# Values in batches, keys ahead in halves, and constant products in a lead-in, in a fused transformer kernel on eight cores

## What was changed

In the first attention the value products of a pair are made in three batches: tiles 0 to 4 after the scores of tile 6, tiles 5 to 8 after those of tile 10, and tiles 9 to 12 after the scores of tile 2 of the next pair. Their probabilities live in eight buffers (four of them over weights that are loaded later), counted on across pairs. The column sums come after the last batch, in another bank, with an accumulator for even and one for odd pairs, and GpSimd makes ten additions a pair and VectorE the last two. The first half of the keys is made one pair further ahead, at tile 10, and the second half at tile 1. The maxima stand at other tiles. The constants come in ten pieces over two buffers, and the gate weights and row parameters are loaded after the last pair. In the second attention the value products are batched by tiles 0 to 3, 4 to 7 and 8 to 12, the shifts come at tile 10 instead of 12, and each part of the lead-in is followed by one product of constants into a score bank.

```diff
 LEAD = 5
-MAX_AT = {5: (0,), 6: (1, 2), 7: (3,), 8: (4, 5), 9: (6,), 10: (7,)}
+CROSS_PV_AT = {2: (8, KT), 6: (0, 4), 10: (4, 8)}
+LEAD_WARM = 1
+SHIFT_AT = 10
+MAX_AT = {1: (0,), 3: (1,), 4: (2,), 5: (3,), 6: (4,), 7: (5,), 8: (6,), 9: (7,)}
+PV_LEFT = 9
+PV_AT = {6: (0, 5), 10: (5, PV_LEFT)}
+V_AT = (6, 7, 8, 9)
+POOL_ADDS = KT - 3
+MAX_FIRST = {4: (0,), 5: (1, 2), 6: (3,), 7: (4,), 8: (5,), 9: (6,), 10: (7,)}
+TURN = 10
 
...
         wmT = sb("w_mem_t", [P, 2, D])
         wg = sb("w_gate", [P, 2, 2 * DC, D])
         wo = sb("w_o", [P, PAIRS, D])
-        craw_const = place("const_r_raw", [P, N_R, P], F32, [top[0] - 4 * (2 * DC * M + 2 * D + 4 * DC * D + PAIRS * D)])
+        craw_const = place("const_r_raw", [P, 2, 4, P], F32, [top[0] - 4 * (2 * DC * M + 2 * D + 4 * DC * D + PAIRS * D)])
+        probx = place("probs_more", [P, 4, 512], F32, [top[0] - 4 * (4 * DC * D + PAIRS * D)])
...
         base = top[0]
...
+        def key_bank(i, j):
+
+            return X[(i + j) % 2]
+
+        def max_x(i, n):
+
+            return X[(i + max(0, n - 1)) % 2]
+
...
-        def summed(kt):
-
-            return max(1, kt)
-
-        def vector_adds(p):
-
-            return (KT - 2, KT - 1) if p < PAIRS - 1 else tuple(range(2, KT, 2))
+            c = V_AT.index(kt) + (VS if p % 2 else 0)
+            return (p // 2 + 1, c) if c < (VT if p % 2 else VS) else None
+
+        def pslot(n):
+
+            return prob[:, n % 8] if n % 8 < 4 else probx[:, n % 8 - 4]
+
+        def pool_adds(p):
+
+            return POOL_ADDS if p < PAIRS - 1 else 4
+
+        def sum_of(p):
+
+            return (acc_odd if p % 2 else acc)[:, 0]
+
+        def wait_summed(eng, p, kt):
+
+            n = pool_adds(p)
+            if kt <= n:
+                eng.wait_ge(pool_added.handle, pool_added.at(p, max(1, kt)))
+            else:
+                eng.wait_ge(dve_added.handle, dve_added.at(p, kt - n))
 
         W1, T1 = (NT, P), (0, OWN)
...
             def pair(p):
 
-                i = p
-                for n, kt in enumerate(range(1, KT)):
-                    if kt in vector_adds(p):
-                        continue
+                i, total = p, sum_of(p)
+                for kt in range(1, pool_adds(p) + 1):
                     pool.wait_ge(p_exp.handle, p_exp.at(i, kt + 1))
-                    if n == 0:
-                        pool.wait_ge(sum_mm.handle, sum_mm.at(i, 0))
-                        pool.tensor_tensor(acc[:, 0], prob[:, 0], prob[:, 1], ALU.add).then_inc(prob_added.handle, 1)
+                    if kt == 1:
+                        if p >= 2:
+                            pool.wait_ge(sum_mm.handle, sum_mm.at(i - 2))
+                        pool.tensor_tensor(total, pslot(KT * p), pslot(KT * p + 1), ALU.add).then_inc(pool_added.handle, 1)
                     else:
-                        pool.wait_ge(prob_added.handle, prob_added.at(i, n))
-                        pool.tensor_tensor(acc[:, 0], acc[:, 0], prob[:, kt % 4], ALU.add).then_inc(prob_added.handle, 1)
-                    if kt in (1, 2) and p < PAIRS - 1:
-                        keys(i + 1, 1 - p % 2, kt - 1)
+                        pool.wait_ge(pool_added.handle, pool_added.at(i, kt - 1))
+                        pool.tensor_tensor(total, total, pslot(KT * p + kt), ALU.add).then_inc(pool_added.handle, 1)
+                    if kt == 1 and p == 0:
+                        keys(1, 1, 0)
+                    if kt == 2 and p < PAIRS - 1:
+                        keys(i + 1, 1 - p % 2, 1)
+                if p < PAIRS - 2:
+                    keys(i + 2, p % 2, 0)
 
...
                 def probs(kt):
 
+                    n = KT * p + kt
                     act.wait_ge(st_mm.handle, st_mm.at(i, kt + 1))
-                    if kt < 4:
-                        act.wait_ge(pv_mm.handle, pv_mm.at(i, 0))
-                        act.wait_ge(prob_added.handle, prob_added.at(i, 0))
-                    else:
-                        act.wait_ge(pv_mm.handle, pv_mm.at(i, kt - 3))
-                        act.wait_ge(prob_added.handle, prob_added.at(i, summed(kt - 4)))
-                    act.activation(prob[:, kt % 4], ST[kt % 2][:], ACT.Exp, scale=HD0 ** -0.5).then_inc(p_exp.handle, 1)
-
+                    if n >= 8:
+                        before, k = divmod(n - 8, KT)
+                        act.wait_ge(pv_mm.handle, pv_mm.at(before, k + 1))
+                        wait_summed(act, before, k)
+                    act.activation(pslot(n), ST[n % 2][:], ACT.Exp, scale=HD0 ** -0.5).then_inc(p_exp.handle, 1)
+
+                j, side = i + 1, 1 - p % 2
+                more = p < PAIRS - 1
                 for kt in range(KT):
                     probs(kt)
-                    if p < PAIRS - 1:
-                        if kt == 1:
-                            queries(i + 1, 1 - p % 2)
-                        if kt == 1:
-                            keys(i + 1, 1 - p % 2, 0)
-                        if kt == 2:
...
+                        if kt == (TURN if p else TURN + 1) and p < PAIRS - 2:
+                            keys(i + 2, p % 2, 0)
+                    if kt == 3 and p:
...
+            def attention_out(p):
+
+                act.wait_ge(pv_mm.handle, pv_mm.at(p))
                 act.activation(attn[:, p], PV[:, 0:NT], ACT.Copy).then_inc(pv_out.handle, 1)
 
             for p in range(PAIRS):
                 pair(p)
+            attention_out(PAIRS - 1)
 
             for j in range(2):
                 act.wait_ge(ff1_mm.handle, ff1_mm.at(0, j + 1))
...
                     act.wait_ge(sc_mm.handle, sc_mm.at(0, n + 1))
                     act.wait_ge(pvc_mm.handle, pvc_mm.at(0, max(0, n - 7)))
                     act.activation(slot(n), st_bank(n), ACT.Exp, scale=float(HC2) ** -0.5).then_inc(pc_exp.handle, 1)
-                    if gr and k == 1:
+                    if gr and k == 3:
                         cross_out(gr - 1)
                     if gr < 2 and k == 5:
...
             def prep_k(i, s, j, first=False):
 
+                if j == 0:
+                    pe.wait_ge(w_split.handle, w_split.at(i))
+                if i == 1 and j == 0:
+                    pe.wait_ge(side_rows.handle, side_rows.at(0))
                 if first:
                     pe.wait_ge(cth_ready.handle, cth_ready.at(0, j + 1))
+                else:
+                    pe.wait_ge(max_read.handle, max_read.at(i - 1, 7 + j))
                 for n, (w, x) in enumerate(((whi, cth), (wlo, cth), (whi, ctl))):
                     if first and n == 2:
                         pe.wait_ge(ctl_ready.handle, ctl_ready.at(0, j + 1))
                     for ch in range(2):
                         o = j * HALF + ch * QUART
-                        last = mm(X[j][:, ch * 512:ch * 512 + QUART], w[s][:, 2], x[:, o:o + QUART], n == 0, n == 2)
+                        last = mm(key_bank(i, j)[:, ch * 512:ch * 512 + QUART], w[s][:, 2], x[:, o:o + QUART], n == 0, n == 2)
                 last.then_inc(k_mm.handle, 1)
 
...
+                    last = mm(max_x(i, n)[:, ch * 512:ch * 512 + QUART], t["qx"][:, h, qt * P:(qt + 1) * P],
                               t["kh1"][:, h, o:o + QUART])
                 last.then_inc(max_mm.handle, 1)
 
...
             def sums(i):
 
-                pe.wait_ge(pv_out.handle, pv_out.at(i))
-                pe.wait_ge(prob_added.handle, prob_added.at(i))
+                wait_summed(pe, i, KT - 1)
                 for h in range(2):
-                    m = mm(PV[64 * h:64 * h + 64, NT:2 * NT], ones[:, 0:64], acc[:, 0, h * NT:(h + 1) * NT])
+                    m = mm(MI[64 * h:64 * h + 64, NT:2 * NT], ones[:, 0:64], sum_of(i)[:, h * NT:(h + 1) * NT])
                 m.then_inc(sum_mm.handle, 1)
+
+            def pv(p, kt):
+
+                pe.wait_ge(p_exp.handle, p_exp.at(p, kt + 1))
+                if kt == 0:
+                    pe.wait_ge(pv_out.handle, pv_out.at(p, 0))
+                    pe.wait_ge(v_read.handle, v_read.at(p // 2))
+                for h in range(2):
+                    r, c = slice(64 * h, 64 * h + 64), p % 2 * P + 64 * h
+                    m = mm(PV[r, 0:NT], par[p // 2 % 2]["v"][:, kt, c:c + 64], pslot(KT * p + kt)[:, h * NT:(h + 1) * NT], kt == 0, kt == KT - 1)
+                m.then_inc(pv_mm.handle, 1)
...
                 def scores(kt):
 
-                    pe.wait_ge(p_exp.handle, p_exp.at(i, max(0, kt - 1)))
+                    n = KT * p + kt
+                    if n >= 2:
+                        before, k = divmod(n - 2, KT)
+                        pe.wait_ge(p_exp.handle, p_exp.at(before, k + 1))
                     k = slice(kt * P, (kt + 1) * P)
                     for h in range(2):
-                        o = ST[kt % 2][:, h * NT:(h + 1) * NT]
+                        o = ST[n % 2][:, h * NT:(h + 1) * NT]
                         mm(o, t["kst"][:, h, k], t["qst"][:, h], True, False)
                         m = mm(o, t["kh1"][:, h, k], t["q2"][:, h], False, True)
```

(191 more changed lines are left out.)

60 lines of the change are left out of this document (29 added, 31 removed).

## What the kernel has to compute

```python
# first attention: 16 heads of 64, context of 1601 rows, 256 tokens
qn = layernorm(x, ln_q_g, ln_q_b)
q = qn @ Wq * scale
k, v = jnp.split(media @ Wkv, 2, axis=-1)
sim = jnp.einsum('bhid,bhjd->bhij', q, k)
sim = jnp.where(media_mask[:, None, None, :], sim, neg_inf)
attn = jax.nn.softmax(sim, axis=-1)
out = jnp.einsum('bhij,bhjd->bhid', attn, v)
x = x + jnp.tanh(attn_gate) * (out_as_rows @ Wo)
...
# second attention: 16 heads of 8, the same context
cq = heads(ci @ cq_w, NH, CHD)
ck, cv = jnp.split(encoder_outputs @ ckv_w, 2, axis=-1)
cctx = sdpa(cq, heads(ck), heads(cv), causal=False)
hidden_states = hidden_states + cctx @ cdense_w
```

## The kernel as it stood

| what | before |
|---|---|
| time, median of 3 runs | 475.64 us (475.03, 475.64 and 484.79) |
| profiled execution | span 484.0 us, beside a highest time of 484.79 us |
| spans of its cores | 471.1 to 484.0 us |
| mean granted clock, cores 0 to 3 / 4 to 7 (medians) | 0.947 / 0.902 |
| PE, DVE, ACT, POOL busy | 433.1, 260.8, 218.6, 163.3 us |
| the same from 143 to 186 us (first attention) | 42.95, 30.00, 27.47, 30.52 us, clock 1.00 |
| the same from 365 to 400 us (second attention) | 34.56, 24.42, 20.34, 0.00 us, clock 0.77 |
| exponential of the first attention, `probs` | 104 of 597 ns |
| reduction of a maximum, first / second attention | 64 of 1022 ns / 48 of 688 ns |
| addition to `prob_sums` on GpSimd | 68 of 1281 ns |
| reciprocal `recip_sum` (in the chain of waits) | 1.77 us |
| gate weights, from issue to landing | 11.7 us |

### Its profile

One profiled execution on the slowest core, in us unless ns is written; L12 is line 12 of the kernel. 1 busy time (PEld: TensorE's weight loads), 2 busy tenths in 40 slices (PEclk: granted clock), 3 DMA queues, 4 the chain that ended last, 5 costly groups with the idle time before them and its releaser, 6 DMA issues.

```text
span 484.0 us, 6981 instructions; the slowest of 8 cores (471.1 to 484.0 us)
## 1 busy us (share of the span) xinstructions
PE 433.1 (89%) x2730; PEld 313.9 (65%) x2730; DVE 260.8 (54%) x404; ACT 218.6 (45%) x403; POOL 163.3 (34%) x154
## 2 busy tenths in 40 slices
PE   0589999999999999989897899999879999989693
PEld 0576676667666766656684779888655454459592
DVE  3866677766777676852403234344639655154313
ACT  2537575766666665545011134406313666741110
POOL 1898848483939293944220012200100000000000
PEclk9869999999999999999987688888876888999969
DMA  7950000100000250040280000000065000000000
GB/s 196 229 199 30 2 16 1 28 0 18 2 16 1 55 180 1 1 142 35 76 282 1 0 0 1 0 1 1 1 205 187 1 0 1 1 2 2 0 1 11
DMA packets 5937, 23.34 MB, mean 48 GB/s; under 512 B 1040, under 2 KB 3088, under 8 KB 4752
## 3 DMA queue, kind: packets, MB, share of 16 engines
q1 hardware_dynamic: 5904, 22.89, 15.5%
HBM read 22.76 MB, written 0.13 MB: 47 GB/s over the span
## 4 chain that ended last, share of the span: by engine, by line
PE 81%; DVE 10%; ACT 3%; DMA 2%; issue 1%; POOL 1%; SPq 1%; ACTq 0%; POOLq 0%; DVEq 0%
PE x L880 25%; PE st L880 24%; PE pv L880 23%; PE mi L880 8%; DMA mask_ints<-in_mask 2%; DVE max_cross L1822 1%; DVE prob_sums L1798 1%; DVE max_parts L1698 1%; PE x L1003 1%; POOL rstd_work L558 1%; DVE recip_sum L1718 1%; ACT cq_blocks L842 1%; DVE bn_stats L1614 0%; DVE k_hi_lo L1472 0%; DVE max_parts L1525 0%
## 5 line engine op out<-in xcount | busy, mean ns | idle before, releaser
L573 POOL TENSOR_TENSOR prob_sums<-prob_sums,probs 128x512 f32<-128x512 f32 x68 | 87.1, 1281 | 19.4 <-ACT probs L701 14.1
L701 ACT ACTIVATE probs<-st 128x512 f32<-128x512 f32 x104 | 60.6, 597 | 54.9 <-PE st L880 50.5
L1525 DVE TENSOR_REDUCE max_parts<-x 128x1 f32<-128x832 f32 x64 | 64.0, 1022 | 27.8 <-PE x L880 27.6
L880 PE MATMUL pv<-probs,v 128*64 128x256 f32 x416 | 64.3, 401 | 1.4 <-DVE recip_sum L1632 1.4
L880 PE MATMUL st<-q_hi_hi,k_hi_lo 128*128 128x256 f32 x208 | 62.7, 326 | 1.1 <-ACT sin_t L678 1.0
L880 PEld LDWEIGHTS st<-q_hi_hi,k_hi_lo 128*128 128x128 f32 x208 | 39.0, 188 | 35.7 <-issue 26.2
L558 POOL TENSOR_TENSOR rstd_work<-rstd_work 128x2 f32<-128x2 f32 x6 | 4.2, 696 | 158.7 <-DVE rstd_work L1469 158.7
L880 PE MATMUL st<-q_lo_shift,k_hi_rows 128*128 128x256 f32 x208 | 53.5, 281 | 0.0
L1822 DVE TENSOR_REDUCE max_cross<-x 128x1 f32<-128x512 f32 x48 | 31.6, 688 | 16.8 <-PE x L880 16.8
L880 PEld LDWEIGHTS st<-q_lo_shift,k_hi_rows 128*128 128x128 f32 x208 | 39.3, 189 | 0.0
L880 PEld LDWEIGHTS pv<-probs,v 128*64 128x64 f32 x416 | 22.0, 135 | 23.2 <-issue 10.4
(11 more groups left out here) (282 smaller groups left out, 896.4 us busy)
## 6 DMA issues: line engine op xcount, KB each, us to landing
w_gate_up<-in_wgu SPq DMA_DIRECT2D x1, 3072.0 KB, 13.8
const_r_raw<-in_const_r SPq DMA_DIRECT2D x1, 2432.0 KB, 12.8
w_ff<-in_w SPq DMA_DIRECT2D x2, 1024.0 KB, 8.2
w_qk<-in_wqk SPq DMA_DIRECT2D x1, 2048.0 KB, 12.2
w_pair<-in_w SPq DMA_DIRECT2D x8, 192.0 KB, 3.2
w_down<-in_wdn SPq DMA_DIRECT2D x1, 1536.0 KB, 18.5
w_o<-in_wo SPq DMA_DIRECT2D x1, 1024.0 KB, 7.9
w_gate<-in_wg SPq DMA_DIRECT2D x1, 1024.0 KB, 11.7
```

The lines of the kernel that those rows point to most:

```text
L573: pool.tensor_tensor(acc[:, 0], acc[:, 0], prob[:, kt % 4], ALU.add).then_inc(prob_added.handle, 1)
L701: act.activation(prob[:, kt % 4], ST[kt % 2][:], ACT.Exp, scale=HD0 ** -0.5).then_inc(p_exp.handle, 1)
L880: return pe.matmul(out, lhsT, rhs, start=start, stop=stop, skip_group_check=True)
L1525: dve.tensor_reduce(mxs[:, qt, h, half:half + 1], X[n % 2][:].rearrange("p (c n) -> p c n", c=2)[:, :, 0:QUART], AX.XY, ALU.max).then_inc( ...
```

## Timing with the edit

New time over old: 0.9547, so faster.

| what | before | after |
|---|---|---|
| median of all runs | 475.33 us (474.85 to 484.79, 4 runs) | 459.20 us (452.93 to 466.50, 4 runs) |
| profiled execution: its own time, span | span 484.0 us | 453.97 us, span 452.2 us |
| ratio after / before | | 0.9547, interval 0.9523 to 0.9571 |

The changed kernel is faster: 475.33 times 0.9547 is 453.8 us, 21.5 us less.

What follows compares the result with a forecast made beforehand. TensorE was taken to bound both attentions, so the order of its products counts: 475.6 - 24 (first attention) - 12 (second attention) + 10 (waits) = 450 us, range 438 to 465.

Steps and rivals of the forecast that it cites:

- The price of a border: TensorE, passing between value and score products: about 0.33 us a block in the first attention, 0.3 us estimated in the second.
- the step that failed: First attention: blocks a pair fall from about 12 to three, saving 3.0 us a pair, 24 us over eight pairs.
- new waits: 10 us given back for TensorE waiting on VectorE's maxima and normalisation, on adds for the sums, and on ScalarE's exponentials.
- The second attention: Blocks of value products fall from 52 to 12: 40 times 0.3 us saves 12 us.
- The constant products: Second attention's lead-in: 18 products run beside maxima of 0.69 us that bound it, costing about nothing.
- The loads: Gate weights, asked for at the first attention's end, land in 11.7 us, by estimate before their layer wants them.

## Looking back

### Why the prediction was right in direction and near in size

**Main cause.** The kernel became 21.5 us faster (predicted 25.6 us, in range) because TensorE, which bounds both attentions, goes back and forth between score products (fp32r, 128 outputs wide) and value products (fp32, 64 or 32 wide) less often. With nothing but the value products of the first attention spread over the tiles again, from 3 blocks a pair to 9, five middle pairs took 122.1 us instead of 114.9 and the kernel 463.5 instead of 453 us. With only those of the second attention spread, from 3 blocks a group to 9, that stretch took 44.7 instead of 39.2 us.

**The price of a border: right by rows, smaller in net.** A border is the passage from scores to a block of value products and back. The prediction read about 0.33 us a block in the first attention from starts of records, and guessed 0.3 us for the second from rows at a granted clock of 0.81. Summed over five middle pairs, the gaps at the borders come to 0.34 us a block, as read. Yet with the blocks spread out again each one more cost only 7.2 / 30 = 0.24 us in the first attention and 5.5 / 23 = 0.24 us in the second, since other gaps of TensorE are larger with the batches (5.5 against 2.1 us in those five pairs). This net price is the one to multiply by. Single extra products in the second attention showed what makes a border: an fp32 product 64 or 32 outputs wide between scores holds them up for 0.36 or 0.34 us, the same product 128 wide for 0.14 us (0.17 at most), and an fp32r product for 0.05 to 0.06 us at 128 and at 64 wide alike. The Trainium skill, TensorEngine Tiling (Array Packing), Key Properties, says that a change of tiling mode drains TensorE. If a product 64 or 32 outputs wide counts as another mode, the fp32 products agree with it, narrow 0.34 to 0.36 us against wide 0.14 us; the fp32r product at 64 wide, 0.06 us, does not show it.

**The first attention: the step that failed.** Nine borders less in each of eight pairs were to bring 24 us, less most of 10 us for new waits. The stretch became only 10.3 us shorter on core 0 and 8.2 us on core 1. For the steady pairs the reckoning held: 3.0 us of borders less 10 / 8 = 1.25 us of waits (all ten taken as the first attention's) is 1.75 us a pair, and five middle pairs became 9.5 us shorter, 1.9 us each. By the starts of records (an estimate) the gaps at their borders shrank by 16 us and the others grew by 6 us. What failed is that the sum took all eight pairs for steady ones: eight times 1.9 would be 15 us, and pair 0 took back most of what is lacking. In the pairs after it the marked waits of PE come to only 3.3 us, where before there were none. Waits of PE from 66 to 200 us, changed kernel (core 3):

```profile
PE st L939 <- POOL k_hi_rows L525: 1.5, 5, 0.3
PE mi L1015 <- DVE neg_max L1618: 1.0, 1, 1.0
PE x L939 <- DVE max_parts L1612: 0.8, 3, 0.4
```

Pair 0 has no pair ahead of it: from its shift products to the next ones it took 26.6 us on the quick cores, against 24.35 us before, although it now ends its count one tile earlier (the products for half the keys of pair 2, 1.1 us, stand there instead). There the batches leave TensorE without value products in tiles 0 to 5 and the keys in halves put the third maximum behind VectorE's low parts. Timeline of PE in pair 0, changed kernel (core 2):

```profile
44.79 0.39 PE L939 MATMUL st<-q_hi_hi,k_hi_lo 128*128 128x256 f32 x1 [0.94 <-ACT probs L750]
...
47.35 0.65 PE L939 MATMUL x<-k_hi_rows,q_hi 128*128 128x416 f32 x2 [0.60 <-DVE max_parts L1612]
49.53 0.62 PE L939 MATMUL x<-k_hi_rows,q_hi 128*128 128x416 f32 x2 [1.53 <-DVE k_hi_lo L1554]
```

Making the value products of pair 0 in smaller portions from tile 3 on took 0.9 us off it and left the 1.5 us wait. With the batches spread in every pair, value products still start at tile 5, and pair 0 was no shorter: up to the query products of pair 1 it took 29.5 us, against 28.5 us. So less than half of its loss comes of the late value products; that the rest comes of the other reordering is argued and not shown. Which part of it, keys in halves or the extra half for pair 2, was not tried alone.

**A cost not foreseen: the clock after those waits.** On four of the eight cores pair 0 lasted not 26.6 but 28.5 to 29.6 us. On three of them the clock was still full when its waits began; on the slowest (29.6 us) it had been low at the start of the pair too (0.63 from 38 to 42 us). Windows of core 0 and of core 1 of the changed kernel; columns: window, PE, PEld, DVE, ACT and POOL busy us with counts, granted clock, DMA share, GB/s:

```profile
46.00:51.00 5.00, 3.14 (x20) 2.17 (x22) 4.92 (x6) 2.84 (x6) 4.60 (x4) 1.00 0.00 0
51.00:56.00 5.00, 5.00 (x40) 3.90 (x37) 1.37 (x3) 2.52 (x6) 2.94 (x3) 1.00 0.01 2
```

```profile
46.00:51.00 5.00, 2.92 (x12) 2.11 (x14) 4.63 (x6) 2.90 (x6) 4.54 (x4) 0.83 0.00 0
51.00:56.00 5.00, 5.00 (x34) 3.32 (x33) 1.03 (x2) 0.93 (x2) 2.07 (x2) 0.83 0.00 0
```

PE is busy for only about 3 of 5 us in both, and on core 1 the clock stood at 1.2 instead of 2.4 GHz for part of both stretches (mean 0.83). Before, PE was busy for 4.98 of those 5 us and the clock stayed at 1.00. The slowest core sets the time, so the waits of pair 0 cost about 2 us more than their length. The Trainium skill, TensorE: Matmul & The Clock Gate, What's actually happening, has the clock go by how busy the engine has recently been. The window of core 1 agrees; core 0 was about as little busy and kept its clock, so busy time in these windows does not by itself tell which core falls.

**The second attention: right in size by luck.** Twelve us were expected of 40 blocks; the stretch became 12.3 us shorter. Its blocks went from 50 by the trace (the last three tiles already stood together) to 12, and 38 x 0.24 is 9.1 us. Two things that the prediction did not price brought about 2.2 us: before, the first five products of this stretch still ran at 1.2 GHz (2.1 us, 1.2 us after), and with the shifts at tile 12 PE then waited for the query blocks, 1.3 us in all. About 1 us stays open. Timelines of PE before, cores 1 and 0:

```profile
360.72 0.63 PE L880 MATMUL st<-cq_blocks,ck_stack 128*128 128x512 f32 x1
361.14 0.63 PE L880 MATMUL x<-ck_stack,cq_blocks 128*128 128x512 f32 x1
```

```profile
374.10 0.49 PE L880 MATMUL st<-cq_blocks,ck_stack 128*128 128x512 f32 x1 [0.36 <-ACT cq_blocks L842]
```

**The constant products: predicted at about nothing, measured at a cost of 1 us.** They ran beside maxima, but in its first 5.7 us the lead-in was at 1.2 GHz and TensorE, not VectorE, bound it: TensorE was busy for all of them and VectorE for 3.6 us, and from one product's start to the next 0.43 us passed. Without them, on core 0, the lead-in was 1.8 us shorter and the second attention 0.7 us longer; in the whole kernel's time (452.5 and 453.2 us without, 452.9 and 454.0 with) it can't be told. Window of core 0 of the changed kernel:

```profile
338.30:344.00 5.70, 5.70 (x14) 4.55 (x15) 3.63 (x6) 1.44 (x4) 0.00 (x0) 0.50 0.95 313
```

**The loads.** The stretch in which the later gate weights are wanted lasted as long as before (113.77 against 113.92 us), as predicted.

### What to carry to other kernels

Where narrow fp32 products alternate with fp32r ones on a TensorE that bounds the stage, read the starts of records at the border, multiply by the number of borders, take off the waits that batching makes, and batch: here a border took 0.34 us by its rows and returned 0.24 us. Then look at the first turn of the loop by itself: it has no earlier work to run between its waits, and it may give back in one turn what one or two steady ones gain (2.3 to 4 us here, against 1.9 us a pair). Products added to raise the clock have to be priced where the clock is still low, since there they take about twice their length (0.43 against 0.23 us here).

### What the runs showed of the hardware that was not expected

- A single fp32r product 64 outputs wide between 128 wide ones cost no more than a 128 wide one (0.06 against 0.05 us to the next start), while an fp32 product cost 0.36 us at 64 wide, 0.34 at 32 wide and 0.14 to 0.17 at 128 wide.
- A border between values and scores took 0.34 us by the starts of its records, but taking it away returned 0.24 us.
- With the same program and about the same waits in pair 0, the clock fell on four cores of eight and not on the others: from 46 to 51 us core 1 was busy for 2.92 us and had a mean clock of 0.83, core 0 was busy for 3.14 us and kept 1.00.
